# A graph layer's fill redrawn: which weight is turned first, and in which layout the third is scaled

## The edit

Layer 0's weight alone is turned before y; W1 is turned in step 0 after the first y, W2 later in step 0. W1, W2 and b1 are loaded on ScalarE's queue, and gamma, beta and b2 as rows broadcast to all partitions on the old queue. VectorE makes the low parts of layer 0's weight before it sums the first adjacency. W2 is now multiplied by gamma, summed and centred by VectorE in its own layout (outputs on partitions) before it is turned; ScalarE copies the turned form out as the high part and VectorE subtracts for the low part. beta's row is made by a multiply and a sum on VectorE, written to memory, and read back broadcast. The 16 matmuls, the widening copies on GpSimd and GpSimd's low part of W2 are gone. b1 is loaded as 4 rows and turned on TensorE. The declarations of tiles and semaphores and the hunks of GpSimd, which only follow this, are left out below (PARTS is 16, the width of the first level of the sums).

```diff
--- before.py
+++ after.py
...
@@ -301,19 +318,29 @@
             load_x(0, 0)
             sp.dma_start(w0_raw[:, :, :], gnn_w.rearrange("(b p) f -> p b f", p=P)).then_inc(s_w_in[0], 16)
             load_adj(0, 0)
-            sp.dma_start(w1_raw[:, :, :], w1.rearrange("(b p) f -> p b f", p=P)).then_inc(s_w_in[1], 16)
             load_x(0, 1)
             load_adj(0, 1)
-            with nc.allow_non_contiguous_dma(reason="three vectors of 512, once"):
-                for col, vec in ((b1_col, b1), (gamma_col, gamma), (beta_col, beta)):
-                    sp.dma_start(col[:, :], vec.rearrange("(k p) -> p k", p=P)).then_inc(s_vectors_in, 16)
-            sp.dma_start(b2_rows[:, :], b2.rearrange("(a d) -> a d", a=1).to_broadcast([P, D])).then_inc(s_vectors_in, 16)
-            sp.dma_start(w2_raw[:, :, :], w2.rearrange("(b p) f -> p b f", p=P)).then_inc(s_w_in[2], 16)
+            sp.dma_start(gamma_rows[:, :], gamma.rearrange("(a k) -> a k", a=1).to_broadcast([P, HID]))\
+                .then_inc(s_gamma_in, 16)
+            sp.dma_start(beta_rows[:, :], beta.rearrange("(a k) -> a k", a=1).to_broadcast([P, HID]))\
+                .then_inc(s_beta_in, 16)
+            sp.dma_start(b2_rows[:, :], b2.rearrange("(a d) -> a d", a=1).to_broadcast([P, D])).then_inc(s_b2_in, 16)
             load_adj(0, 2)
+
+            def spread_beta():
+
+                sp.wait_ge(s_beta_col, 1)
+                with nc.allow_non_contiguous_dma(reason="256 numbers, once"):
+                    sp.dma_start(beta_row.rearrange("(b p) -> p b", p=P), beta_col[:, :]).then_inc(s_beta_row, 16)
+                sp.wait_ge(s_beta_row, 16)
+                sp.dma_start(beta_w2[:, :], beta_row.rearrange("(a d) -> a d", a=1).to_broadcast([P, D]))\
+                    .then_inc(s_beta_w2, 16)
 
             def step(i, c):
                 if live(i, c + 3):
                     load_adj(i, c + 3)
+                if is_step(i, c, 1):
+                    spread_beta()
                 if live(i, c + 2):
                     load_x(i, c + 2)
                 if live(i, c - 3):
...
@@ -380,8 +399,6 @@
                     for g in range(2):
                         nc.gpsimd.tensor_tensor(x1_b2[:, c % 2, g], x1[:, g], b2_half[:, :], ALU.add)\
                             .then_inc(s_x1_b2, 1)
-            pool.wait_ge(s_vectors_in, 16 * 4)
-            widen(beta_wide, beta_col)
             run(pool, step)
 
         @block.scalar
@@ -410,6 +427,8 @@
 
             def relu_h(i, c, b):
 
+                if is_step(i, c, 0) and b == 0:
+                    act.wait_ge(s_b1, 1)
                 act.wait_ge(s_z_ps, nth(i, c, KH, 2 * b + 1))
                 for m in (2 * b, 2 * b + 1):
                     nc.scalar.activation(h[:, m], z_banks(i, c)[b][:, (m % 2) * 2 * P:(m % 2 + 1) * 2 * P],
@@ -426,14 +445,14 @@
 
                 for j in range(2):
                     act.wait_ge(s_w_ps[2], j + 1)
-                    nc.scalar.activation(w2t[:, 2 * j:2 * j + 2], bank[6 + j][:, :], ACT.Copy).then_inc(s_w2t, 1)
-
-            def scale_w2():
-
-                act.wait_ge(s_w2t, 2)
-                for k in range(KH):
-                    nc.scalar.activation(w2g[:, k, 0:D], w2t[:, k, :], ACT.Copy, scale=gamma_col[:, k:k + 1])\
-                        .then_inc(s_w2g, 1)
+                    nc.scalar.activation(w2c[HIGH][:, 2 * j:2 * j + 2, 0:D],
+                                         bank[6 + j][:, :].rearrange("p (k d) -> p k d", k=2), ACT.Copy)\
+                        .then_inc(s_w_hi[2], 1)
+
+            def end_w2():
+
+                nc.scalar.activation(w2c[HIGH][:, :, D:D + 2], ones[:, :, :], ACT.Copy).then_inc(s_w2_ends, 1)
+                nc.scalar.activation(w2c[LOW][:, :, D:D + 2], zeros[:, :, :], ACT.Copy).then_inc(s_w2_ends, 1)
 
             def copy_x_t(i, c):
                 act.wait_ge(s_x_ps, nth(i, c))
@@ -453,10 +472,8 @@
                 if is_step(i, c, 0):
                     copy_adj_t(0, 0)
                     scale_edges(0, 0)
-                    copy_w2()
-                if is_step(i, c, 1):
-                    act.wait_ge(s_centred, 1)
-                    nc.scalar.activation(w2c[HIGH][:, :], w2g[:, :], ACT.Copy).then_inc(s_w_hi[2], 1)
+                    high_parts(1, w1t, ps_z)
+                    end_w2()
                 if live(i, c):
                     act.wait_ge(s_g_ps, nth(i, c))
                     if later(i, c, 4):
@@ -466,7 +483,9 @@
                     copy_x_t(i, c + 1)
                     scale_adj(i, c + 1)
                 if is_step(i, c, 0):
-                    scale_w2()
+                    copy_w2()
+                    act.wait_ge(s_b1_ps, 1)
+                    nc.scalar.activation(b1_col[:, :], bank[2][:, 0:KH], ACT.Copy).then_inc(s_b1, 1)
                 if live(i, c - 1):
                     relu_h(i, c - 1, 0)
                     relu_h(i, c - 1, 1)
@@ -487,11 +506,12 @@
                                              bias=shift2[:, (c - 3) % 2, g:g + 1],
                                              scale=rstd2[:, (c - 3) % 2, g:g + 1]).then_inc(s_out, 1)
 
+            act.dma_start(w1_raw[:, :, :], w1.rearrange("(b p) f -> p b f", p=P)).then_inc(s_w_in[1], 16)
+            act.dma_start(w2_raw[:, :, :], w2.rearrange("(b p) f -> p b f", p=P)).then_inc(s_w_in[2], 16)
+            act.dma_start(b1_rows[:, :], b1.rearrange("(k p) -> k p", p=P)).then_inc(s_b1_in, 16)
             copy_x_t(0, 0)
             high_parts(0, wab, ps_y)
-            high_parts(1, w1t, ps_z)
             scale_adj(0, 0)
-            act.wait_ge(s_vectors_in, 16 * 4)
             run(act, step)
 
         @block.vector
@@ -509,15 +529,41 @@
                     nc.vector.tensor_tensor(parts[LOW][:, k], banks[k][:, :], parts[HIGH][:, k].bitcast(fp32),
                                             ALU.subtract).then_inc(s_w_lo[n], 1)
 
-            def centre_w2():
-
-                dve.wait_ge(s_beta_ps, 1)
-                nc.vector.tensor_copy(beta_w2[:, :], bank[7][:, 0:D]).then_inc(s_beta_w2, 1)
-                dve.wait_ge(s_sum_ps, 1)
-                dve.wait_ge(s_w2g, KH)
-                nc.vector.scalar_tensor_tensor(
-                    out=w2g[:, :, 0:D], in0=bank[6][:, 0:D].unsqueeze(1).to_broadcast([P, KH, D]), scalar=-1.0 / HID,
-                    in1=w2g[:, :, 0:D], op0=ALU.mult, op1=ALU.add).then_inc(s_centred, 1)
+            def weigh(out, rows, total, s_mult, s_parts, s_total):
+
+                nc.vector.tensor_tensor(out[:, :, :], w2_raw[:, :, :], rows[:, :].unsqueeze(1).to_broadcast([P, D // P, HID]),
+                                        ALU.mult).then_inc(s_mult, 1)
+                dve.wait_ge(s_mult, 1)
+                nc.vector.tensor_reduce(w2_parts[:, :, :], out[:, :, :].rearrange("p b (s k) -> p b s k", s=PARTS), AX.X,
+                                        ALU.add).then_inc(s_parts, 1)
+                dve.wait_ge(s_parts, 1)
+                nc.vector.tensor_reduce(total[:, :], w2_parts[:, :, :], AX.X, ALU.add).then_inc(s_total, 1)
+
+            def scale_w2():
+
+                dve.wait_ge(s_w_in[2], 16)
+                dve.wait_ge(s_gamma_in, 16)
+                weigh(w2s, gamma_rows, w2_sums, s_w2_mult, s_w2_parts, s_w2_sums)
+                dve.wait_ge(s_w2_sums, 1)
+                nc.vector.tensor_scalar(w2_shift[:, :], w2_sums[:, :], -1.0 / HID, None, ALU.mult)\
+                    .then_inc(s_w2_shift, 1)
+                dve.wait_ge(s_w2_shift, 1)
+                for b in range(D // P):
+                    nc.vector.tensor_scalar(w2s[:, b], w2s[:, b], w2_shift[:, b:b + 1], None, ALU.add)\
+                        .then_inc(s_centred, 1)
+
+            def weigh_beta():
+
+                dve.wait_ge(s_beta_in, 16)
+                weigh(w2_scratch, beta_rows, beta_col, s_beta_mult, s_beta_parts, s_beta_col)
+
+            def low_w2():
+
+                for j in range(2):
+                    dve.wait_ge(s_w_hi[2], j + 1)
+                    part = slice(2 * j, 2 * j + 2)
+                    nc.vector.tensor_tensor(w2c[LOW][:, part, 0:D], bank[6 + j][:, :].rearrange("p (k d) -> p k d", k=2),
+                                            w2c[HIGH][:, part, 0:D].bitcast(fp32), ALU.subtract).then_inc(s_w_lo[2], 1)
 
             def sum_adj(i, c):
 
@@ -608,6 +654,8 @@
                 if live(i, c):
                     low_yb(i, c, 0)
                 if live(i, c - 2):
+                    if is_step(i, c, 2):
+                        dve.wait_ge(s_beta_w2, 16)
                     dve.wait_ge(s_rstd_h, nth(i, c - 2))
                     if later(i, c - 2, 1):
                         dve.wait_ge(s_f_ps, nth(i, c - 3, 2, 1))
@@ -620,6 +668,8 @@
                     invert_counts(0, 0)
                     sum_adj(0, 1)
                     invert_sums(0, 1)
+                    low_parts(1, w1t, ps_z)
+                    scale_w2()
                 if live(i, c - 3):
                     if is_last(i, c - 3):
```

(87 more changed lines are left out.)

## What the kernel has to compute

```python
# layer 0: mean aggregation
agg = einsum('bij,bjf->bif', adj, x) / maximum(adj.sum(-1, keepdims=True), 1e-6)
x = layernorm(x + relu(concatenate([x, agg], 2) @ W.T))          # W: 256 x 512
# layer 1: two hypergraph convolutions, H = (adj != 0), w = first row of adj
def conv(x, W, b):
    m = Be[:, :, None] * einsum('nce,nch->neh', H, x @ W.T)
    return Dn[:, :, None] * einsum('nce,neh->nch', H, m) + b
h = relu(conv(x, W1, b1))                                        # W1: 512 x 256
h = (h - mean(h)) * rsqrt(var(h) + 1e-5) * gamma + beta
x = layernorm(x + (conv(h, W2, b2) + x))                         # W2: 256 x 512
```

## The kernel as it stood

| what | value |
|---|---|
| time, median of 3 runs | 454.93 us (454.24 to 455.48) |
| the profiled execution, its own time | 455.29 us |
| its span | 453.4 us |
| TensorE busy | 432.0 us, 95% |
| VectorE busy | 403.7 us, 89% |
| ScalarE busy | 295.5 us, 65% |
| GpSimd busy | 209.6 us, 46% |
| TensorE busy from 60 to 120 us | 59.94 of 60.00 us |
| TensorE busy from 0 to 12, 12 to 24, 24 to 36, 36 to 48 us | 3.06, 11.02, 10.98, 10.50 us |
| chain of waits, whole span | TensorE 79%, VectorE 11% |

### One profiled run, no edit

How to read it: one execution, slowest core, us unless ns; L and a number is a source line. 1 busy time by engine, 2 the same in 40 slices (tenths; PEclk the granted TensorE clock), 3 DMA queues, 4 the chain that set the end, 5 groups by cost and what they waited for, 6 DMA issues and landing times.

```text
span 453.4 us, 10334 instructions
## 1 busy us (share of the span) xinstructions
PE 432.0 (95%) x3112; PEld 398.9 (88%) x3112; DVE 403.7 (89%) x1355; ACT 295.5 (65%) x715; POOL 209.6 (46%) x302
## 2 busy tenths in 40 slices
PE   2898999999999999999999999999999999999993
PEld 2777999999999999999999999999999999999992
DVE  2599899999999999999999999999999999999775
ACT  2565667666676766667676666767666777766572
POOL 1146444455554445555534555554455555445541
PEclk9999999999999999999999999999999999999998
DMA  7511112121212211131221212122111222210002
GB/s 166 101 48 47 48 48 62 52 66 59 69 46 69 69 44 61 57 69 46 69 69 43 65 55 69 46 69 69 49 60 54 69 51 65 71 48 23 25 26 69
DMA packets 38148, 27.13 MB, mean 60 GB/s; under 512 B 4208, under 2 KB 37616, under 8 KB 38128
## 3 DMA queue, kind: packets, MB, share of 16 engines
q1 hardware_dynamic: 38128, 26.89, 21.3%
HBM read 18.49 MB, written 8.39 MB: 59 GB/s over the span
## 4 chain that ended last, share of the span: by engine, by line
PE 79%; DVE 11%; issue 4%; ACT 2%; DMA 2%; POOL 1%; SPq 0%; DVEq 0%; POOLq 0%
PE bank L774 42%; PE bank L859 17%; PE bank L784 5%; PE bank L838 5%; PE bank L811 2%; PE bank L752 2%; PE bank L867 2%; DMA w_raw<-in_L_gnn_W_dram 2%; DVE picked L529 2%; PE bank L763 1%; PE bank L764 1%; ACT h L415 1%; DVE yb_low L582 1%; DVE stats L563 1%; DVE h_low L577 1%
## 5 line engine op out<-in xcount | busy, mean ns | idle before, releaser
L345 POOL TENSOR_TENSOR rstd<-veps,minus_half 128x2 f32<-128x2 f32 x64 | 44.9, 701 | 130.7 <-DVE veps L572 130.7
L415 ACT ACTIVATE h<-bank,b_col 128x256 f32<-128x256 f32 x128 | 53.5, 469 | 30.0 <-PE bank L774 30.0
L859 PE MATMUL bank<-w2c_high,h_high 128*128 128x258 f32 x256 | 68.4, 294 | 0.3 <-ACT h_high L419 0.3
L277 POOL TENSOR_TENSOR h_sq<-h_sq 128x256 f32<-128x256 f32 x62 | 44.5, 740 | 47.4 <-ACT h_sq L423 47.4
L859 PE MATMUL bank<-w2c_low,h_high 128*128 128x258 f32 x256 | 65.8, 283 | 0.0
L577 DVE TENSOR_TENSOR h_low<-h,h_high 128x512 fp32r<-128x512 f32 x64 | 44.3, 691 | 14.0 <-ACT h_high L419 12.2
L452 ACT ACTIVATE yb_high<-bank 128x256 fp32r<-128x256 f32 x64 | 24.5, 383 | 44.8 <-PE bank L774 44.8
L774 PE MATMUL bank<-u_t_high,w1t_high 128*128 128x256 f32 x256 | 50.7, 280 | 0.0
L774 PE MATMUL bank<-u_t_high,w1t_low 128*128 128x256 f32 x256 | 50.6, 279 | 0.0
L774 PE MATMUL bank<-u_t_low,w1t_high 128*128 128x256 f32 x256 | 50.5, 279 | 0.0
L859 PEld LDWEIGHTS bank<-w2c_high,h_high 128*128 128x128 f32 x256 | 48.7, 190 | 0.5 <-DVE q_sb L588 0.5
(11 more groups left out here) (102 smaller groups left out, 1191.7 us busy)
## 6 DMA issues: line engine op xcount, KB each, us to landing
x_sb<-in_x_dram SPq DMA_DIRECT2D x32, 256.0 KB, 4.5
out_dram<-out_sb SPq DMA_DIRECT2D x32, 256.0 KB, 2.2
adj_sb<-in_adj_dram SPq DMA_DIRECT2D x32, 128.0 KB, 2.1
hub_sb<-in_adj_dram SPq DMA_DIRECT2D x64, 64.0 KB, 4.1
w_raw<-in_L_gnn_W_dram SPq DMA_DIRECT2D x3, 512.0 KB, 4.4
b_rows<-in_L_gnn_b_dram SPq DMA_DIRECT2D x1, 128.0 KB, 4.2
b_col<-in_L_gnn_b_dram SPq DMA_DIRECT2D x1, 2.0 KB, 5.0
gamma_col<-in_L_gnn_gamma_dram SPq DMA_DIRECT2D x1, 2.0 KB, 5.7
```

What stands on the lines that cost most here:

```text
L277: ops.tensor_tensor(h_sq2[:, b], h_sq[:, 2 * b], h_sq[:, 2 * b + 1], ALU.add).then_inc(s_h_sq2, 1)
L345: nc.gpsimd.tensor_tensor(rstd, veps[:, :], minus_half[:, :], ALU.pow).then_inc(s_rstd, 1)
L415: nc.scalar.activation(h[:, m], z_banks(i, c)[b][:, (m % 2) * 2 * P:(m % 2 + 1) * 2 * P], ACT.Relu, bias=b1_col[:, m:m + 1]).then_inc(s_h, 1)
L859: mm(ps_q[g][:, 0:D + 2], h_split[part][:, m, g, :], w2c[other][:, m, :], start=((part, m, other) == (HIGH, 0, HIGH)), stop=((part, m) == ...
```

## A guess before measuring

After the fill TensorE bounds the kernel, so only the stream's start moves: 7.9 us lost less 4.8 gained is 3.1 later, less 1.5 taken back leaves +1.6 us, giving 456.5 us, range 453.8 to 459.2.

## Measured

Run time went up by 2.9%.

| kernel | median us | runs | ratio to before (95% interval) |
|---|---|---|---|
| before | 454.7 (452.94 to 455.48) | 6 | |
| after | 467.37 (466.76 to 469.08) | 6 | 1.0292 (1.0273 to 1.0312) |

The change made the kernel 12.7 us slower by the medians, which is 2.8%; the ratio in the table is not their quotient and says 2.9%. The profiled execution after took 466.84 us with a span of 464.8 us, 11.4 more than before. The stores of finished pairs are good marks: the first is issued at 79.5 us (69.5 before), the last at 462.2 (450.8 before). So 10.0 us are lost ahead of the first store and 1.4 in the 31 pairs behind it.

A forecast was written before the change was run, and what follows sets the result against it.

The forecast's parts named there:

- beta's round trip: In the fill, beta's trip through memory might hold up the next load of x, up to 1.5 us more.
- The gain of the earlier y: At the start, y needs only its own weight, so it begins at about 9.6 instead of 14.38: 4.8 us gained.
- VectorE's added work: In the fill, 5.4 us ahead of the first pre1 and net 2.5 ahead of u's low part: 7.9 us lost.
- TensorE took back: Later in the fill, TensorE recovers the 1.5 us in which it had waited for h's low part.
- the dropped matmuls: The 16 matmuls left out of the fill lie where TensorE now waits, and bring nothing.
- The prediction's way to a faster kernel: VectorE's passes overlap waits, y at 8.7, part of dropped matmuls' 3.8 us counts: about 452.8 us; over 0.3% faster 0.17.

## Looking back

### Why the prediction was wrong

**The range and the size.** Forecast was 456.5 us (453.8 to 459.2), slower with a chance of 0.52; it came to 467.37. The direction was right, the size was not.

**The step that failed: beta's round trip, called "a smaller risk", "up to 1.5 us more", and left out of the sum.** It is the main cause of the outcome. With the write, the wait and the read left out the kernel took 459.10 us instead of 467.37, so the trip costs 8.3 of the 12.7 us. The prediction put no measured price on the write. It took 9.04 us from issue to completion, and the chain of waits hands that straight to the load of x, 5.09 us more, on which TensorE waited 5.79 us. Behind that wait TensorE ran at a granted clock of 0.56 from 54 to 57 us, which costs about 1.3 us of the three by an estimate from that row. Issued 4.3 us earlier the write still took 9.4 us, though its packets had passed within 1.2 us of the issue; the other 8.2 us lie between the last packet and the completion, and why they are so long stays open. The page before had a warning, though too small a one: the three loads of 2.0 KB in separate numbers took 5.0 to 5.9 us to land, longer than a load of 256.0 KB (4.5), while the 2.2 us of the stores were of whole rows.

The Trainium skill ("DMA: Bandwidth & Descriptors") gives about 2 us of fixed cost for one transfer on the path it describes (Anatomy of one DMA) and says that a non-contiguous last dimension becomes one descriptor for each element (Rules for kernel authors). The 9.04 us is far above the first figure. The 272 packets recorded behind the early write agree with one for each of its 256 numbers, but as they had passed so soon, their number alone does not explain the time.

**Both of its effects were needed to see the cost.** The prediction saw only that the trip holds up the load of x. VectorE also waited 5.23 us for the row. With x loaded ahead of the wait for the write the kernel took 466.78 us, with VectorE's wait for the row taken away and x still held 467.70 us, so each alone costs the whole.

**The gain of the earlier y.** The prediction had the first y start at 9.6 us, a gain of 4.8. It started at 10.56 instead of 14.38, a gain of 3.8, as layer 0's weight was turned 1.8 us later than before, not 1 us, with W1 and W2 under way beside it. And only 2.7 us of it reached VectorE, whose next sums started at 17.00 instead of 19.70: the first y took 5.2 us where it had taken 4.1.

**VectorE's added work.** The prediction set 7.9 us of it against the gain, so that u's low part, and with it the second pair's g, would come 3.1 us later. This part of the mechanism held in the trace: the passes measured 1.21 and 1.22 (W2), 1.22 and 1.22 (beta), 1.26 (W2's low parts) and 0.88 for both additions, and u's low part came 4.0 us later. But the near agreement of 3.1 and 4.0 is in part luck. From those sums to u's low part VectorE took 17.7 us instead of 11.0, 6.7 more and not 7.9, and 2.7 of gain stand against it, not 4.8: two terms that were both too large. Of the 4.0 TensorE took back 1.4 us, where 1.5 was forecast. The fill without the trip was thus forecast at +1.6 and shows +2.6 at the third pair's y. The medians give 4.4 us for the kernel without the trip (459.10 against 454.69, by the interval 3.0 to 5.6), so 459.10 lies just inside the predicted range, but more than twice the forecast loss. Of the rest, 1.1 us came up over the 31 pairs behind the first store in the profiled executions, and nothing tried shows why. That the passes for W2 make the gap ahead of its turn, 4.38 us of TensorE, is read from the trace; no run took them out.

**What the sum left out: TensorE's clock.** The prediction counted the new gap as harmless, since the dropped matmuls "lie where TensorE now waits". Behind that gap of 4.38 us the granted clock was 0.50 to 0.55 until 33 us, and the second pair's y took 4.2 us instead of 2.9. In the changed kernel this did not set the second g, which still waited 0.95 us for VectorE. It shows once that wait is gone: with beta's two passes left out as well VectorE was ready 2.4 us earlier and g only 1.06 us, and the kernel stayed at 1.0090 of before.

**The prediction's way to a faster kernel** (about 452.8 us, if the earlier start counted and the dropped matmuls too) did not come about. The new order alone, on the kernel before, started y at 9.95 us and ended at 455.01 us against 454.18: the earlier start only lengthened waits further on.

### What to carry to other kernels

A value that leaves the chip's buffers and comes back pays the completion of a write and then a whole load, in series; price the write by the profile's own rows of the same kind (separate small numbers, not whole rows; the nearest here, 5.0 to 5.9 us, was still short of 9.04), and keep it off a queue that carries the stream's loads. When a wait is split over two engines, removing either shows nothing; remove the cause. A fill is worth what the last wait in it gives up: y started 3.8 us earlier here and nothing came of it, because VectorE's added work filled the stretch that followed, and TensorE, left idle, came back at half clock.

### What the runs showed of the hardware

- 1.0 KB written as 256 separate numbers was complete 9.04 us after its issue in the changed kernel, 9.4 where x was loaded ahead of the wait (39.42 to 48.83) and where the write was issued early (34.84 to 44.24), and 10.3 where VectorE did not wait for the row (38.2 to 48.5), whatever was issued ahead of it; 256.0 KB stores in rows took 2.2 us.
- Much of that time lies behind the packets. Issued early, its packets had passed by 36.0 us and it was complete at 44.2. In the changed kernel no packet of any queue is recorded from 43.5 to 48.2 us, when it was complete.
- The first y took 5.2 us after the change (10.56 to 15.77) and 4.1 before (14.38 to 18.48). Its pairs of 512-column matmuls follow each other at 0.85 us, in the changed kernel to its end and in the one before to 17.07 us, where they took 0.46 later on, though the granted clock reads 1.00 in these windows. The Trainium skill ("TensorE: Matmul & The Clock Gate", Wait — 56ns, not 53.3ns?) gives 426.7 ns for one such matmul at 1.2 GHz and 215.7 at 2.4: the rows agree with the pace of 1.2 GHz, and the column of the windows doesn't show it.
